# Early loads for four stages, and a cross-attention output projection in high and low parts

**Trace summary.** The page is one execution under the profiler, slowest core; times in us unless marked ns, Lnnn a source line. Parts: engine busy times, 40 slices in busy tenths (PEclk is TensorE's granted clock), DMA queues, the critical chain, the costliest instruction groups (busy, mean ns, idle before and its releaser), DMA issues. The chain is left out here.

```text
span 2640.0 us, 61881 instructions
## 1 busy us (share of the span) xinstructions
PE 2220.4 (84%) x23706; PEld 1826.4 (69%) x23706; DVE 1535.9 (58%) x3219; ACT 1117.2 (42%) x2476; POOL 744.2 (28%) x713
## 2 busy tenths in 40 slices
PE   3899999999999998699972769935999997874795
PEld 2688888888888887466671647724999996562573
DVE  4577766767667775766656413354655655357534
ACT  1555655655565655355531023312444443242131
POOL 1122222222222221611121733312333332311542
PEclk7999999999999999889866989977999998996897
DMA  4100000000000000000009323342222221006234
GB/s 150 30 20 18 17 17 18 21 21 17 17 20 18 17 21 2 25 2 2 2 2 304 110 89 100 104 147 67 68 62 67 67 62 29 17 3 204 81 99 142
DMA packets 100338, 150.28 MB, mean 57 GB/s; under 512 B 16186, under 2 KB 68328, under 8 KB 97770
## 3 DMA queue, kind: packets, MB, share of 16 engines
q1 hardware_dynamic: 88746, 122.09, 16.0%
q0 software_dynamic: 10752, 25.25, 2.7%
q10 hardware_dynamic: 704, 1.05, 0.2%
HBM read 103.01 MB, written 49.47 MB: 58 GB/s over the span
## 5 line engine op out<-in xcount | busy, mean ns | idle before, releaser
L395 POOL TENSOR_TENSOR xm_cxl<-xm_cx,xm_cxh 128x512 fp32r<-128x512 f32 x64 | 81.6, 1276 | 656.1 <-ACT xm_cxh L567 656.1
L429 PE MATMUL xm_KA<-xa_wkvh,xm_cxh 128*128 128x512 f32 x512 | 212.1, 414 | 17.5 <-POOL xm_cxl L395 16.4
L628 ACT ACTIVATE xm_pr<-xm_sm,xm_neg 128x257 f32<-128x257 f32 x256 | 128.9, 505 | 217.3 <-DVE xm_neg L725 217.3
L429 PE MATMUL xm_KA<-xa_wkvh,xm_cxl 128*128 128x512 f32 x512 | 202.9, 396 | 0.0
L429 PE MATMUL xm_KA<-xa_wkvl,xm_cxh 128*128 128x512 f32 x512 | 202.6, 396 | 0.0
L2802 POOL TENSOR_TENSOR lm_cxl<-lm_cx,lm_cxh 128x512 fp32r<-128x512 f32 x64 | 82.6, 1290 | 254.9 <-DVE lm_cxh L3020 254.9
L764 DVE TENSOR_TENSOR xm_oT<-xm_S,xa_bv 128x512 f32<-128x512 f32 x64 | 44.2, 691 | 154.0 <-PE xm_S L539 154.0
L539 PE MATMUL xm_S<-xm_pT,xm_V 128*128 128x128 f32 x1024 | 128.8, 280 | 0.0
L390 POOL TENSOR_TENSOR xm_krs<-xm_kss,main_neg_half 128x8 f32<-128x8 f32 x64 | 104.7, 1636 | 80.3 <-DVE xm_kss L669 80.3
L429 PEld LDWEIGHTS xm_KA<-xa_wkvh,xm_cxh 128*128 128x128 f32 x512 | 97.0, 190 | 40.5 <-POOL xm_cxl L395 16.6
L539 PEld LDWEIGHTS xm_S<-xm_pT,xm_V 128*128 128x128 f32 x1024 | 120.9, 194 | 5.0 <-issue 4.0
(11 more groups left out here) (495 smaller groups left out, 6344.2 us busy)
## 6 DMA issues: line engine op xcount, KB each, us to landing
dram_f_rows<-r_blank SPq DMA_DIRECT2D x16, 1028.0 KB, 10.9
q_xg<-dram_f_rows SPq DMA_DIRECT2D x128, 128.5 KB, 2.1
xm_cx<-in_ctxT SPq DMA_DIRECT2D x64, 256.0 KB, 2.7
lm_cx<-in_ctxT SPq DMA_DIRECT2D x64, 256.0 KB, 3.2
lm_v<-dram_la_v_last SPq DMA_DIRECT2D x64, 136.0 KB, 3.3
r_w<-in_f_W SPq DMA_DIRECT2D x6, 1408.0 KB
q_back<-dram_f_outs SPq DMA_DIRECT2D x16, 512.0 KB, 4.4
q_back<-dram_f_outs SPq DMA_DIRECT2D x16, 256.0 KB, 3.8
```

Source lines behind the costliest of these rows:

```text
L395: pool.tensor_tensor(cxl[k][:, :, :], cx[k][:, :, :], cxh[k].bitcast(F32)[:, :, :], ALU.subtract).then_inc(cx_cut, 1)
L429: mm = pe.matmul(out, a, b, start=(i == 0), stop=(i == len(flat) - 1))
L628: act.activation(pr[:, j, :], sm[:, j, :], ACT.Exp, bias=neg[:, j:j + 1], accum_out=tot[:, j:j + 1]).then_inc(exp_out, 1)
```

**Timings so far.**

| what | us |
|---|---|
| median of 3 runs (2633.37 to 2640.12) | 2639.32 |
| the profiled execution, and its span | 2641.75, 2640.0 |
| PE, DVE, ACT, POOL busy over the span | 2220.4, 1535.9, 1117.2, 744.2 |
| 120 to 700 us, inside cross-attention: PE, DVE, ACT busy of 580 | 564.35, 404.09, 344.93 |
| PE's wait for the scaled probabilities, 60 to 1050 us | 25.2 in 33 waits |
| first layernorm starts; cross-attention's weights are issued from; its main block starts | 10.61; 24.63; 52.76 |
| x (2048 KB), Wq (2048 KB), Wo (2048 KB): from issue to landing | 8.3, 10.9, 16.5 |
| last output projection of cross-attention starts; second layernorm starts | 1049.60; 1058.89 |
| time mixing: weights issued from, first product | 1072.73, 1079.53 |
| linear attention: weights issued from, first product | 1795.94, 1810.35 |

**Reference program.**

```python
h = layernorm(x)                                   # 64 x 32 x 256
q = rmsnorm((h @ Wq + bq).reshape(64, 32, 16, 128), qn_w)
k = rmsnorm((ctx @ Wk + bk).reshape(64, 257, 4, 128), kn_w)
v = (ctx @ Wv + bv).reshape(64, 257, 4, 128)
p = softmax(q @ k.T * 128 ** -0.5 + mask)          # 64 x 16 x 32 x 257
x = x + (p @ v).reshape(64, 32, 2048) @ Wo
```

**Patch.** Four stages hand their loads to the layernorm ahead of them, whose block issues them, and linear attention two memsets as well. x is loaded in four parts, and the first layernorm waits for each part.

In cross-attention the high parts of the weights are made by ACT, and those of `wo` are new. The attention output is written as `o32`, ACT copies it to `oTh` and POOL subtracts for `oTl`; 48 float32r products of 128x256 replace the 16 float32 ones, in the first batch of the next group. The exponentials overwrite the scores (`sm`), and `pr` is gone. The squares of the queries are no longer one instruction and one DVE sum but 16 instructions of ACT with an accumulated sum, written over `ksq`, and stand ahead of the squares of the keys.

```diff
 def layernorm(..., load=None, arrived=None, fill=None):
+            if load:
+                @block.sync
+                def _(sp):
+                    load(sp)
...
+                        if arrived and t % 4 == 0:
+                            dve.wait_ge(arrived[t // 4], 16)
                         dve.bn_stats(stats[:, t, :], x_sb[:, t, :]).then_inc(stats_done, 1)
...
 # cross-attention, POOL
+                    def outputs_rest(n, i):
+                        pool.wait_ge(oh_ready, n + 1)
+                        cols = slice(i * SQ, (i + 1) * SQ)
+                        pool.tensor_tensor(oTl[:, :, cols], o32[:, :, :], oTh.bitcast(F32)[:, :, cols], ALU.subtract).then_inc(ol_ready, 1)
...
 # PE
+                    def project(g):
+                        out = T[0][:, 0:D]
+                        pe.wait_ge(wol_ready, SPG)
+                        pe.wait_ge(oh_ready, g * SPG + SPG)
+                        for h in range(QH):
+                            pe.matmul(out, oTh[:, h, :], woh[:, h, :], start=(h == 0), stop=False)
+                            pe.matmul(out, oTh[:, h, :], wol[:, h, :], start=False, stop=False)
+                        pe.wait_ge(ol_ready, g * SPG + SPG)
+                        for h in range(QH):
+                            pe.matmul(out, oTl[:, h, :], woh[:, h, :], start=False, stop=False)
...
+                            turning = i == 0 and not first
+                            if turning:
+                                next_keys(0)
...
                                 pe.matmul(SJ[j][:, 0:SK], qT[:, i, 4 * j:4 * j + 4, :], kT[:, j, :], start=True, stop=True).then_inc(s_ready, 1)
+                                if turning and j < 2:
+                                    queries_turned(j + 2)
...
+                            if turning:
+                                project(g - 1)
...
 # ACT
                     def query_squares(g):
                         act.wait_ge(q_out, g * 4 + 4)
-                        act.activation(qsq[:, :, :], qb[:, :, :], ACT.Square).then_inc(qsq_done, 1)
+                        for h in range(QH):
+                            if h == 2 * NKV:
+                                act.wait_ge(q_half, g + 1)
+                            ins = act.activation(ksq[:, h % (2 * NKV), :], qb[:, h, :], ACT.Square, accum_out=qss[:, h:h + 1])
+                            if h == 2 * NKV - 1:
+                                ins.then_inc(q_half, 1)
+                        ins.then_inc(qsq_done, 1)
+                        act.wait_ge(qsq_done, g + 1)
...
+                    def outputs_upper(n, i):
+                        act.wait_ge(ot_out, n + 2)
+                        act.activation(oTh[:, :, i * SQ:(i + 1) * SQ], o32[:, :, :], ACT.Copy).then_inc(oh_ready, 1)
...
-                                act.activation(pr[:, j, :], sm[:, j, :], ACT.Exp, bias=neg[:, j:j + 1],
+                                act.activation(sm[:, j, :], sm[:, j, :], ACT.Exp, bias=neg[:, j:j + 1],
...
                                 context(n + 3, (i + 1) % 2, g * 2 + (i + 3) // 2 + 1)
+                            if i == 1 and more:
+                                query_squares(g + 1)
                             if has2:
                                 squares(n + 2, i % 2)
-                            if i == 1 and more:
-                                query_squares(g + 1)
                             if i == SPG - 1 and more:
-                                queries_turned(g + 1)
+                                queries_turned(g + 1, (0, 1))
+                            outputs_upper(n, i)
+                            if i == SPG - 1 and more:
+                                queries_turned(g + 1, (2, 3))
...
 # DVE
                     def query_sums(g):
                         dve.wait_ge(qsq_done, g + 1)
-                        dve.tensor_reduce(qss[:, :], qsq[:, :, :], AX.X, ALU.add).then_inc(q_step, 1)
-                        dve.wait_ge(q_step, g + 1)
                         dve.tensor_scalar(qss[:, :], qss[:, :], 1.0 / HD, RMS_EPS, ALU.mult, ALU.add).then_inc(qss_ready, 1)
```

More of the change, by code:

```diff
@@ L144, in _ @@
             def _(pool):
+                if fill:
+                    fill(pool)
                 for h in range(2):
@@ L182, in cross_attention @@
         wkvh, wkvl = (osc.sb(n, [P, CH, 2 * KVW], F32R) for n in ("wkvh", "wkvl"))
-        wo = osc.sb("wo", [P, QH, D])
+        with scope(nc, "xw") as whole:
+            wo = whole.sb("wo", [P, QH, D])
+        wol = osc.sb("wol", [P, QH, D], F32R)
+        woh = osc.sb("woh", [P, QH, D], F32R)
         bq = osc.sb("bq", [P, QH * HD])
@@ L193, in cross_attention @@
         w_loaded = osc.sem("w_loaded")
+        wo_loaded = osc.sem("wo_loaded")
         with scope(nc, "xl") as sc:
@@ L214, in cross_attention @@
             kT_ready = sc.sem("kT_ready")
-            with nc.Block() as block:
[L216 to L231, removed]
@@ new lines, in load @@
+            def load(sp):
+                sp.dma_start(clT[:, :, :], ctx_lastT).then_inc(cl_loaded, 16)
+                for dst, src in ((wkv[:, :, 0:KVW], w["Wk"].rearrange("(h p) n -> p h n", p=P)),
+                                 (wkv[:, :, KVW:2 * KVW], w["Wv"].rearrange("(h p) n -> p h n", p=P)),
+                                 (bk[:, :], w["bk"].rearrange("(o n) -> o n", o=1).to_broadcast([P, KVW])),
+                                 (kn[:, :], w["kn_w"].rearrange("(p o) -> p o", o=1)),
+                                 (qn[:, :], w["qn_w"].rearrange("(p o) -> p o", o=1))):
+                    sp.dma_start(dst, src).then_inc(kv_w_loaded, 16)
+                sp.dma_start(wq[:, :, :], w["Wq"].rearrange("(h p) n -> p h n", p=P)).then_inc(wq_loaded, 16)
+                sp.dma_start(wo[:, :, :], w["Wo"].rearrange("(h p) n -> p h n", p=P)).then_inc(wo_loaded, 16)
+                for dst, src in ((bv[:, :], w["bvT"]),
+                                 (bq[:, :], w["bq"].rearrange("(o n) -> o n", o=1).to_broadcast([P, QH * HD]))):
+                    sp.dma_start(dst, src).then_inc(w_loaded, 16)
+                for i in range(GQ):
+                    sp.dma_start(mask[i * SQ:(i + 1) * SQ, :], w["mask"][0, :, :]).then_inc(w_loaded, 16)
@@ L233, in _ @@
+            norm(load)
+            pt = sc.pb("pt", [P, BLK])
+            pk = sc.pb("pk", [P, BLK])
+            pv = sc.pb("pv", [P, BLK])
+            with nc.Block() as block:
                 @block.gpsimd
@@ L256, in _, with key_value_rest, query_rest @@
                 def _(dve):
+                    def key_value_rest():
+                        dve.wait_ge(upper_ready, 1)
+                        dve.tensor_tensor(wkvl[:, :, :], wkv[:, :, :], wkvh.bitcast(F32)[:, :, :], ALU.subtract)
+                    def query_rest(c):
+                        dve.wait_ge(upper_ready, 2)
+                        dve.tensor_tensor(wql[:, c, :], wq[:, c, :], wqh.bitcast(F32)[:, c, :], ALU.subtract)
                     ch = Chain(dve, step)
+                    dve.wait_ge(kv_w_loaded, 5 * 16)
+                    key_value_rest()
                     dve.wait_ge(k_ready, 1)
-                    dve.wait_ge(kv_w_loaded, 5 * 16)
                     k3 = pk[0:B, :].rearrange("p (n c) -> p n c", n=NKV)
@@ L264, in _ @@
                     dve.tensor_scalar(ss[:, :], ss[:, :], 1.0 / HD, RMS_EPS, ALU.mult, ALU.add).then_inc(ss_ready, 1)
+                    dve.wait_ge(wq_loaded, 16)
+                    query_rest(0)
                     dve.wait_ge(k_ready, 2)
@@ L270, in _ @@
                     ch.link(dve.tensor_scalar(qn[:, :], qn[:, :], SCALE, None, ALU.mult))
+                    query_rest(1)
                     dve.wait_ge(kT_ready, 1)
                     dve.tensor_scalar(kT_last[:, :, :], pt[:, 0:NKV * B].rearrange("p (n b) -> p n b", n=NKV), kn[:, 0:1], None, ALU.mult)
[L274 to L280, removed]
+                @block.scalar
+                def _(act):
+                    act.wait_ge(kv_w_loaded, 5 * 16)
+                    act.activation(wkvh[:, :, :], wkv[:, :, :], ACT.Copy).then_inc(upper_ready, 1)
+                    act.wait_ge(wq_loaded, 16)
+                    act.activation(wqh[:, :, :], wq[:, :, :], ACT.Copy).then_inc(upper_ready, 1)
+                    act.wait_ge(wo_loaded, 16)
+                    act.activation(woh[:, :, :], wo[:, :, :], ACT.Copy)
         with scope(nc, "xm") as sc:
@@ L306, in cross_attention @@
             pT = sc.sb("pT", [P, NKV, 2, P])
-            oT = sc.sb("oT", [P, QH, P])
-            vw_pair = oT[0:B, :, :].rearrange("p (o a) c -> p o (a c)", a=2)
-            vw_at = (vw_pair[:, 0:NKV, :], vw_pair[:, NKV:2 * NKV, :], sm[0:B, :, 0:D], pr[0:B, :, 0:D])
+            o32 = sc.sb("o32", [P, QH, SQ])
+            with scope(nc, "vw") as table:
+                vw_at = [table.sb(f"vw_at{h}", [P, NKV, D])[0:B, :, :] for h in range(GQ)]
+            oTh, oTl = (sc.sb(n, [P, QH, P], F32R) for n in ("oTh", "oTl"))
```

(148 more changed lines are left out.)

72 lines of the change are left out of this document (28 added, 44 removed).

**After the run.** Change in run time: +3.0%.

| | median us | ratio to the kernel before, 95% interval |
|---|---|---|
| before | 2637.91 (2633.37 to 2640.12, 4 runs) | |
| changed | 2717.72 (2714.68 to 2719.14, 4 runs) | 1.0303 (1.0285 to 1.0321) |

A forecast was written before the change was run, and what follows sets the result against it. Cross-attention was taken as bound by PE, with almost no slack against the softmax chain. From 2639 us, minus 33 for the edges, minus 7 for the projection, plus 75 for the delayed softmax gave 2674 us, range 2605 to 2712.

The forecast's parts named there:

- The main cause: Cross-attention loop: squares ahead of the key squares delay each third batch's softmax some 6 us; 15 groups lose 75 to 90 us.
- the first squares: Ahead of cross-attention's loop: query squares take back 4 us of the about 17 us by which its main block comes sooner.
- The projection: Cross-attention's output projection: 48 half products cost about 5.9 us against 7.17; 19 us gained, about 12 taken back, net 7.
- what the projection no longer hides: Cross-attention loop: turned queries and cut context, no longer hidden behind the output projection, take back about 12 us.
- The edges: Starts of linear attention, cross-attention, time mixing and self-attention come sooner through earlier loads: together minus 33 us.

**Why the prediction was right on the side and wrong on the size.**

The forecast was 2674 us, slower, in a range up to 2712; the kernel took 2717.72.

**The main cause was named rightly.** In cross-attention 16 accumulating squares of the queries were put ahead of the key squares on ACT. They hold up DVE's key sums; DVE adds the mask behind these, so the softmax of each group's third batch comes late and PE stands. With one square of the 16 alone the changed kernel took 2641.69 us in place of 2717.72. With the squares alone, the kernel before went from 2641.8 to 2717.2 us. The third batch of each group grew by 4.5 to 4.7 us for it, 66 to 71 us in 15 groups, and the start by 7.

**Its size was estimated from the wrong neighbour, and made good by a low choice.** The forecast took 0.35 to 0.43 us a square, 5.6 to 6.9 us for 16, from exponentials of 257 columns spaced by 0.51. The squares came every 0.29 to 0.31 us, with one gap of 0.44 at the halfway wait, and took 4.8 us in all. The Trainium skill, "VectorE: DVE Perf Modes", section "The TRN2 errata", gives ScalarE 224 cycles at 1.2 GHz plus one per column out of SBUF, 0.29 us for 128 columns by an estimate; the rows agree. The forecast then charged 75 us, the low end of its own 75 to 90. With the squares alone in the kernel before, the key sums began 4.7 us later, counted from the start of the batch, and the last scaled probabilities and the end of the batch came 4.7 us later too: nothing of the delay was absorbed.

**The lower clock cost next to nothing in the loop and up to 3 us ahead of it.** The forecast did not have it. After standing for 3.9 us PE started its products every 0.43 us in place of 0.23, some 2.4 us for twelve. But with the squares alone in the kernel before, PE, after such products, still waited 0.63 us for ACT's scaled probabilities. The work it did slowly took up time in which it would have waited. Only ahead of the loop, where ACT's copies wait for PE, did 24 products take 7.0 us in the changed kernel, and 8.4 with the squares alone, in place of 5.5; so the first squares cost 7 us where the forecast had 4.

**The step that failed: the low part of the outputs was taken to be free.** The forecast charged POOL's new subtraction, which forms the low part of the attention output, nothing and gave no reason. In three batches of each group DVE's scaling of the key sums starts while it runs. That instruction on eight elements took 0.17 us before and takes 0.84 at the median now, and all 47 that began while a subtraction ran ended 25 to 31 ns after it. The mask additions stand behind it. With the subtraction over one head of 16 the scaling was back at 0.17 us and the kernel took 2685.09 us in place of 2717.72; the three batches gained 0.5 to 0.8 us each, 33 us in 15 groups and 35 up to the next stage. The Trainium skill has the mechanism in "SBUF — State Buffer", section "Who interferes with whom": VectorE and GpSimd share a pair of ports under an exclusive lock, and a `tensor_scalar` in a two-port mode waits for a GpSimd instruction that began first. This trace agrees, with ends at 662.63 and 662.60 us.

**The projection was expected to gain 7 us and gained nothing.** The forecast took 19 us off for cheaper products and put 12 back for what the projection no longer hides; the 12 came from no row. For 48 half products at half of 0.23 us the sum is 5.5 us, where it wrote 5.9. With the product of the last context row, the projection takes 5.98 us in place of 7.45, a little more than forecast. But with both delays taken out a group still took 61.0 us against 60.6, of which 0.3 are the one square left. PE now waits 0.5 us a group for the cut context, the scores with the turned queries between them take 3.0 us, where both took 2.4, and the 24 products around them, now in three runs, 6.1 in place of 5.8. From the first scores to the next stage that kernel was 5.4 us over the one before, up to 4 of them the square's (0.3 in 15 groups, an estimate). So this term was 8 to 12 us off.

**The edges were right in sum, not one by one.** Forecast 33 us. Cross-attention's first scores came 10.8 us sooner (18 gained by the loads, 7 lost to the squares), linear attention was 15.0 shorter and self-attention 9.3, 35 together, where 13, 12 and 5 were forecast. Linear attention gained 12 to 13 in the three kernels with a part left out. Time mixing was to give 3 and gave nothing: its first product came 3.3 us sooner after its layernorm, and its stage took 315.5 us against 315.2. The same code took 310.1 us in another profile, so that 3 us there are not resolved.

The sum as the profiles have it: 2640 - 35 (edges) + 66 (squares in the loop) + 35 (subtraction) + 5 (projection and what moved with it) is 2711; the profiled span is 2714.6. The forecast of 2674 lacked 35 us for one instruction and 12 for the projection, of which 9 came back from the squares and 2 from the edges.

With one square and one head, both delays out, the kernel took 2605.47 us, ratio 0.9854: 3% lost and 1.5% gained hang on two pieces of work on other engines, neither of which changes PE's own. What the 16 squares would cost behind the key squares, where the one instruction of 2048 columns stood before, no run shows.

**What to carry to other kernels.**

Before an instruction is split or moved on an engine with much idle time, look at who waits for the instructions behind it in program order. Here 4.8 us of squares stood ahead of a 1.2 us pair of key squares that the next softmax needed, on an engine 45% busy. New work on GpSimd is charged not by its busy time alone but by the VectorE instruction that it meets: find the small ones that stand ahead of the critical chain, and place the new work beside others. And a lower clock after a wait is charged only where something waits for PE: it was worth 1.5 to 3 us ahead of the loop and next to nothing in it.

**What was not expected of the hardware.**

- A VectorE `tensor_scalar` on 128x8 elements took 0.17 us alone and up to 1.06 us when a 1.28 us GpSimd `tensor_tensor` on SBUF had begun, and it ended within 0.03 us of it. The 128x512 `tensor_reduce` of VectorE, which overlapped the same GpSimd instruction by up to 0.45 us, stayed at its length (0.68 us).
- A TensorE wait of 3.9 us in a loop that had run at a granted clock of 1.00 was followed by products at 0.43 us a start for about 5 us (granted clock 0.50), then 0.23 again. With the wait gone (one square of 16) the clock stayed at 1.00 in that batch. The twelve slow products took 2.4 us more, but the batch shrank by 4.5 us in all, as much as the key sums had been late (they began 5.50 us into the batch, and 0.99 with one square).
